# A delta-rule recurrence with a smaller state layout and one update for each pair of batches

### What does this kernel compute?

```python
def step(state, inp):                      # 16 heads, state 16 x 16 for each head and batch
    q_t, k_t, v_t, a_t, b_t = inp
    state = a_t[..., None, None] * state
    stored = jnp.einsum('bhij,bhj->bhi', state, k_t)
    delta = b_t[..., None] * (v_t - stored)
    state = state + jnp.einsum('bhi,bhj->bhij', delta, k_t)
    o_t = jnp.einsum('bhij,bhj->bhi', state, q_t)
    return (state, o_t)
...
_, outs = jax.lax.scan(step, state0, (qT, kT, vT, aT, bT))
```

### What was edited?

`state` and `s_dec` lose the axis `r` (two groups a tile), so each holds 64 elements a batch and partition instead of 128. The reads are issued for each of the four row groups (32 rows, 32 columns, a PSUM bank for each group) instead of two 64-row matmuls of 64 columns. `xo` is formed for each pair of batches on its own 64 partitions, with a semaphore for each pair. The writes no longer place their result in a column block of their own group, and the memset of those PSUM columns, with the two waits ahead of it, is gone.

```diff
-        state, s_at = view(at - NT * 4 * NH, [B, 2, 2, 2, DH])
-        s_dec, s_at = view(s_at, [B, 2, 2, 2, DH])
+        state, s_at = view(at - NT * 4 * NH, [B, 2, 2, DH])
+        s_dec, s_at = view(s_at, [B, 2, 2, DH])
...
-        xo_ok = sem("xo_ok")
+        xo_ok = [sem("xo_ok0"), sem("xo_ok1")]
...
# GpSimd
-                            ins = pool.tensor_tensor(s_dec[:, b].rearrange("p a r e x -> p (a r) e x"), state[:, b].rearrange("p a r e x -> p (a r) e x"),
-                                                     f.unsqueeze(1).unsqueeze(3).broadcast_to([P, 4, 2, DH]), ALU.mult)
+                            ins = pool.tensor_tensor(s_dec[:, b], state[:, b], f.unsqueeze(1).unsqueeze(3).broadcast_to([P, 2, 2, DH]), ALU.mult)
...
# ScalarE
-                    act.wait_ge(xo_ok, 2 * t + 1)
+                    act.wait_ge(xo_ok[0], 2 * t + 1)
+                    act.wait_ge(xo_ok[1], 2 * t + 1)
...
# TensorE
                         pe.wait_ge(s_ok[g], n + 1)
-                        for rr in range(2):
-                            rows = slice(64 * rr, 64 * rr + 64)
+                        for r in range(4):
                             for hh in range(2):
                                 for b in (2 * g, 2 * g + 1):
-                                    mm = pe.matmul(four_heads(ps[32 * b:32 * b + 32, rr, 0:P], hh),
-                                                   wq_t5[rows, t, hh, par, b, :], state[rows, b, :, :, hh, :],
+                                    mm = pe.matmul(ps[32 * b:32 * b + 32, r, 32 * hh:32 * hh + 32],
+                                                   wq_t5[32 * r:32 * r + 32, t, hh, par, b, :], state[32 * r:32 * r + 32, b, :, hh, :],
                                                    start=True, stop=True, skip_group_check=True)
                         mm.then_inc(r_mm[g], 1)
                     for g in range(2) if n < 2 * NT - 1 else ():
-                        pe.wait_ge(xo_ok, n + 1)
+                        pe.wait_ge(xo_ok[g], n + 1)
...
-                                    mm = pe.matmul(own_block(ps[32 * r:32 * r + 32, 4 + b, 0:P], r, hh),
+                                    mm = pe.matmul(halves(ps[32 * r:32 * r + 32, 4 + b, 0:64])[:, :, hh, :],
...
# VectorE
-                dve.wait_ge(wq_act, NT)
-                dve.wait_ge(wq_dve, NT // 2)
-                step(dve.memset(ps[:, 4:8, 0:P], 0.0))
...
-                    dve.wait_ge(r_mm[0], n + 1)
-                    dve.wait_ge(r_mm[1], n + 1)
-                    if t >= 2:
-                        dve.wait_ge(comb_ok, t - 1)
-                    dve.scalar_tensor_tensor(out=xo[:, n % 4, :].rearrange("p (r x) -> p r x", r=2),
-                                             in0=u_tok[:, t, :].rearrange("p (r x) -> p r x", r=2),
-                                             scalar=half_mask[:, par:par + 1], in1=ps[:, 0:2, 0:P], op0=ALU.mult, op1=ALU.add
-                                             ).then_inc(xo_ok, 1)
+                    for g in range(2):
+
+                        own = slice(64 * g, 64 * g + 64)
+                        dve.wait_ge(r_mm[g], n + 1)
+                        if t >= 2:
+                            dve.wait_ge(comb_ok, t - 1)
+                        dve.scalar_tensor_tensor(out=xo[own, n % 4, :].rearrange("p (r x) -> p r x", r=4),
+                                                 in0=u_tok[own, t, :].rearrange("p (r x) -> p r x", r=4),
+                                                 scalar=half_mask[own, par:par + 1], in1=ps[own, 0:4, 0:64], op0=ALU.mult, op1=ALU.add
+                                                 ).then_inc(xo_ok[g], 1)
...
-                                out=state[:, bs, a_half].rearrange("p b r e x -> p b (r e x)"), in0=ps[:, 4 + 2 * g:6 + 2 * g, 64 * a_half:64 * a_half + 64],
-                                scalar=half_mask[:, a_half:a_half + 1], in1=s_dec[:, bs, a_half].rearrange("p b r e x -> p b (r e x)"),
+                                out=state[:, bs, a_half].rearrange("p b e x -> p b (e x)"), in0=ps[:, 4 + 2 * g:6 + 2 * g, 32 * a_half:32 * a_half + 32],
+                                scalar=half_mask[:, a_half:a_half + 1], in1=s_dec[:, bs, a_half].rearrange("p b e x -> p b (e x)"),
                                 op0=ALU.mult, op1=ALU.add)
```

More of the change, by code:

```diff
@@ L184, in build @@
         rnorm, at = view(at, [NT, 2 * NH])
-        state, s_at = view(at - NT * 4 * NH, [B, 2, 2, 2, DH])
-        s_dec, s_at = view(s_at, [B, 2, 2, 2, DH])
-        assert s_at <= at, s_at
+        state, s_at = view(at - NT * 4 * NH, [B, 2, 2, DH])
+        s_dec, s_at = view(s_at, [B, 2, 2, DH])
         dt_bias, at = view(at, [NH])
@@ L1507, in _, with halves @@
                 pe.wait_ge(wq_dve, NT // 2)
[L1509 to L1515, removed]
+                def halves(v):
+                    return v.rearrange("p (a e x) -> p a e x", a=2, e=2)
                 for n in range(2 * NT):
@@ L1541, in _ @@
                         mm.then_inc(s_mm[g], 1)
-                pe.wait_ge(xo_ok, 2 * NT)
+                pe.wait_ge(xo_ok[0], 2 * NT)
+                pe.wait_ge(xo_ok[1], 2 * NT)
                 for t in range(NT):
@@ L1976, in _ @@
                             ins = dve.scalar_tensor_tensor(
-                                out=state[:, bs, a_half].rearrange("p b r e x -> p b (r e x)"), in0=ps[:, 4 + 2 * g:6 + 2 * g, 64 * a_half:64 * a_half + 64],
-                                scalar=half_mask[:, a_half:a_half + 1], in1=s_dec[:, bs, a_half].rearrange("p b r e x -> p b (r e x)"),
+                                out=state[:, bs, a_half].rearrange("p b e x -> p b (e x)"), in0=ps[:, 4 + 2 * g:6 + 2 * g, 32 * a_half:32 * a_half + 32],
+                                scalar=half_mask[:, a_half:a_half + 1], in1=s_dec[:, bs, a_half].rearrange("p b e x -> p b (e x)"),
                                 op0=ALU.mult, op1=ALU.add)
                         ins.then_inc(s_ok[g], 1)
-                dve.wait_ge(xo_ok, 2 * NT)
+                dve.wait_ge(xo_ok[0], 2 * NT)
+                dve.wait_ge(xo_ok[1], 2 * NT)
                 combine(NT - 1)
```

### Where does the old version spend its time?

The page is one execution under the profiler, slowest core; times in us unless marked ns, Lnnn a source line. Parts: engine busy times, 40 slices in busy tenths (PEclk is TensorE's granted clock), DMA queues, the critical chain, the costliest instruction groups (busy, mean ns, idle before and its releaser), DMA issues. The chain is left out here.

```text
span 1361.2 us, 32103 instructions
## 1 busy us (share of the span) xinstructions
PE 1188.3 (87%) x13844; PEld 752.9 (55%) x13844; DVE 744.7 (55%) x1562; ACT 541.2 (40%) x941; POOL 335.6 (25%) x433
## 2 busy tenths in 40 slices
PE   7988999989889999999888776766767699999998
PEld 5654222322222225668363564555555599999997
DVE  4366999779879801322759685466445721212121
ACT  2213778667567772221655632322211211111111
POOL 3214100554730304001132501265200240000100
PEclk9989999989889999997959575555555899999999
DMA  9862201201200015100000000000003459988882
GB/s 330 224 178 88 86 33 36 57 21 28 65 21 24 28 36 192 38 0 0 0 3 0 3 3 2 4 4 4 4 4 136 148 216 392 347 305 294 287 301 79
DMA packets 71112, 136.91 MB, mean 101 GB/s; under 512 B 9337, under 2 KB 44988, under 8 KB 65084
## 3 DMA queue, kind: packets, MB, share of 16 engines
q1 hardware_dynamic: 67100, 122.50, 27.0%
q0 software_dynamic: 3872, 12.37, 2.4%
HBM read 108.53 MB, written 27.17 MB: 100 GB/s over the span
## 5 line engine op out<-in xcount | busy, mean ns | idle before, releaser
L1690 DVE TENSOR_REDUCE arena<-ps 128x1 f32<-128x512 f32 x512 | 326.9, 684 | 60.5 <-PE ps L1216 58.1
L957 ACT ACTIVATE arena<-ps 128x1024 f32<-128x1024 f32 x256 | 247.9, 1022 | 75.1 <-PE ps L1275 74.9
L1635 PEld LDWEIGHTS ps<-arena 128*128 128x128 f32 x1472 | 167.8, 192 | 3.0 <-issue 1.2
L1635 PE MATMUL ps<-arena 128*128 128x128 f32 x1472 | 168.2, 274 | 1.3 <-issue 0.9
L1288 PE MATMUL ps<-arena 128*32 128x512 f32 x1024 | 138.4, 613 | 0.6 <-ACT arena L957 0.6
L1275 PE MATMUL ps<-arena 98*128 98x512 bf16 (+1 forms) x512 | 136.8, 388 | 0.8 <-ACT arena L957 0.5
L1216 PE MATMUL ps<-arena 64*128 64x512 bf16 (+2 forms) x512 | 117.8, 394 | 9.2 <-DMA arena<-q_rest 5.4
L1216 PEld LDWEIGHTS ps<-arena 64*128 64x128 bf16 (+2 forms) x512 | 28.9, 93 | 160.3 <-DVE arena L1690 132.3
L1143 ACT ACTIVATE arena<-ps 128x256 f32<-128x256 f32 x92 | 35.3, 384 | 204.6 <-PE ps L1635 204.6
L2079 DVE TENSOR_TENSOR arena<-ps,arena 128x256 f32<-128x256 f32 x92 | 39.1, 425 | 138.0 <-ACT arena L1143 138.0
L699 POOL TENSOR_TENSOR rstd<-var_eps,minus_half 128x1 f32<-128x1 f32 x64 | 38.6, 604 | 245.9 <-DVE var_eps L1676 245.9
(11 more groups left out here) (248 smaller groups left out, 1683.8 us busy)
## 6 DMA issues: line engine op xcount, KB each, us to landing
arena<-in_ew SPq DMA_DIRECT2D x23, 2048.0 KB, 8.4
arena<-in_ew SPq DMA_DIRECT2D x23, 1024.0 KB, 11.4
arena<-in_x_t SPq DMA_DIRECT2D x4, 2048.0 KB, 14.3
xs_dram<-arena POOLq DMA_DIRECT2D x1, 5911.0 KB, 20.8
arena<-xs_dram SPq DMA_DIRECT2D x1, 4626.0 KB, 24.0
q_main<-arena SPq DMA_DIRECT2D x8, 512.0 KB, 6.0
arena<-q_main SPq DMA_DIRECT2D x8, 512.0 KB, 7.1
av_dram<-arena SPq DMA_DIRECT2D x16, 256.0 KB, 2.0
```

Of the source, the lines that this page charges most:

```text
L957: act.activation(prob[:, n % 2, 2 * g:2 * g + 2, :], ps[:, 2 * g:2 * g + 2, :], ACT.Exp, scale=DH ** -0.5).then_inc(exp_out, 1)
L1635: mm = pe.matmul(ps[:, m, (2 * half + i) * ET:(2 * half + i + 1) * ET], ew1[:, slot, c, col:col + P], xst[:, t % 2, c, :], start=(c == 0), ...
L1690: dve.tensor_reduce(mxq[:, m % 2, half, qt, c:c + 1], ps[:, bank, :], AX.X, ALU.max).then_inc(max_out, 1)
```

### How fast was the old version?

| | |
|---|---|
| Time, median of 3 runs | 1361.52 us (1359.64 to 1363.19) |
| Profiled execution, its own time | 1363.19 us |
| Its span | 1361.2 us |
| PE busy in the span | 1188.3 us, 87% |
| DVE busy | 744.7 us, 55% |
| ACT busy | 541.2 us, 40% |
| POOL busy | 335.6 us, 25% |

### What happened to the run time?

Run time went up by 0.8%.

The changed kernel takes 1372.31 us (median of 4 runs, 1369.77 to 1374.64) against 1361.32 us before (1359.64 to 1363.19) in the same comparison: a ratio of 1.008, 95% interval 1.0056 to 1.0103. It is slower by about 11 us, where 10.5 us less were forecast. The profiled execution took 1369.11 us, its span is 1367.1 us.

The account below looks back on a forecast made before the run. A chain of reads, xo update, writes and state update was taken to bound the recurrence, no engine being full. About 11 us of step gains plus 0.5 for the memset, less 1 for semaphore gaps, gave 10.5 less: 1351 us, range 1345 to 1360.

Parts of the forecast that it names:

- the state update would shorten from 342 to about 272 ns: State update of the recurrence: operands fall from 128 to 64 elements a partition, shortening a pair by about 0.14 us.
- the reads, twice as many and half as wide, would take as long as before: Reads of the recurrence: twice as many 32x32 matmuls of half the columns, the phase staying at about 1.19 us.
- the first half of xo would start early: Split xo: first half starts about 0.8 us after the first read, not 1.33; pair 0's writes begin about 0.5 us earlier.
- The sum for the steps: Recurrence: 16 plain steps less 0.55 us each and 15 combine steps less 0.15 us each, about 11 us.
- The way to be slower that was named: Recurrence: both pairs' reads finish together, adding 15.4 us of VectorE work against about 9 saved; 1368 us; chance of slower 0.08.

### Why was the prediction wrong?

The change made the kernel slower, 1372.31 us against 1361.32, a ratio of 1.008 (1.0056 to 1.0103), where 10.5 us less were forecast. The cause is the number of TensorE instructions. The 32-row reads raise a step of the recurrence from 192 to 256 matmul and weight-load records, and TensorE is supplied with them in blocks of 256, one in 3.75 us on average (29 of them from 869.37 to 978.01 us of the changed kernel's trace). A step of 256 records thus takes 3.75 us, while the steps before took 3.20 and, with the combine in the first half, 3.67. The recurrence grew from 104.8 to 116.7 us, and 30.6 us of it are pauses of TensorE that the profile puts down to issue.

Three runs carry this, each against the reading that the split update was at fault. With one update for each pair of batches put alone on the kernel before, at 192 records a step, the pauses were all but absent (0.5 us in all) and the kernel took 1353.5 us beside 1359.32. With 64 records of matmuls that nothing reads added to each step of the kernel before, and nothing else, it took 1366.7 us beside the same 1359.32, and the pauses appeared at the same place in the writes. With 64 such records added to each step of the changed kernel, 320 a step, the recurrence took 144.1 us in the single run; that is 27.4 us over the changed kernel, where the supply foretold 29. By 256 records the stage took 3.70 us in the changed kernel and 3.67 in this one.

The Trainium skill, "Runtime: NRT & Kernel Launch", section "Instruction fetch mechanics", says that instructions are refilled in 16 KiB blocks of 256. The traces agree: 2048 more records made 8 more packets on the instruction queue, each of 16,384 bytes in the trace. The same section says that this fetch is hidden because instructions are dispatched more slowly than they are filled in. That does not hold in this stage. The writes' 64 weight loads and 64 matmuls start within about 0.9 us, 7 ns a record, while a block in 3.75 us supplies one in 14.6 ns; the measurement decides.

Point by point:

- That the state update would shorten from 342 to about 272 ns was right: it measured 280 ns on the mean of 124.
- That the reads, twice as many and half as wide, would take as long as before was right in time and wrong in what was counted. They took 1.03 us where they had taken 1.19. But the length of a burst is not the cost of its instructions. This is the step that failed: the prediction priced the added records by how fast 64 of them run when they are at hand, so its sum has them at nothing, with no term for how many arrive in a step. What the sum had at nothing measured 30.6 us of pauses, and turned the forecast fall into a rise of 11.9 us in the stage.
- That the first half of xo would start early was right: 0.68 us after the first read (0.8 was forecast), with the writes of pair 0 at 1.20 us instead of 1.86. The early start was then lost in the pause: with xo joined again, one update for all four batches, the changed kernel took 1369.51 us, and its ratio to the kernel before, 1.0043 to 1.0083, overlaps that of the change itself, 1.0056 to 1.0103; its pauses shrank from 30.6 to 12.9 us.
- The sum for the steps (0.55 us less in each of 16 plain steps, 0.15 in each of 15 with the combine of two xo blocks) was half right. With the split update alone, the plain step fell by 0.59 us, to 2.61, where 0.55 was forecast with the small state. The combine step did not gain 0.15 us; it lost 0.12 in the first half and 0.19 in the second, where the kernel before takes 3.20 us for it and not the 3.67 that was read from two steps of the first half and used for all. 16 plain steps less 0.59 and 15 combine steps more by about 0.15 come to 7 us, and the stage shortened by 6.5.
- The way to be slower that was named, reads of both pairs finishing together so that the second xo costs its full length, did not occur; the xo pair ran in 0.99 us while the writes had begun.

The trace before held the warning. In the two stages around the recurrence, TensorE paused for issue, by 0.3 to 1.6 us, about once in each unit of 128 matmul records and their weight loads, at a place that moved by 5 to 11 records from unit to unit. From the end of one pause to the end of the next it was 3.6 to 4.3 us there. At 192 records in 3.20 us, or 256 in 4.27, the recurrence lay at the slow end of that, and the change took it below: 256 records in the 2.65 us that were forecast for a plain step.

The packets on the instruction queue show where the time of a block goes. In the changed kernel TensorE resumed 2.20 to 2.97 us after a packet had started, and the next packet started 1.03 to 1.70 us after TensorE had resumed; a packet took 0.90 to 1.44 us. So the transfer is about a third of the 3.75 us, and in the rest the queue moves nothing. That TensorE waits for this very packet is read from the order of the events, which is the same at every pause. With packets of up to 1.05 us TensorE resumed after 2.20 to 2.43 us, with longer ones after 2.49 to 2.97. The writes resumed after about 3.46, 3.74 or 4.02 us, more often 3.46 with the joint xo (16 of 29 times, 6 of 29 in the changed kernel), and this makes the recurrence of the changed kernel's trace 3.6 us longer than that with the joint xo.

What stays open: what the time ahead of a packet and behind it is made of, and why the whole comes in steps of about 0.28 us. Nor was the small state tried with 64-row reads, or the changed reads with fewer instructions.

### What carries over to other kernels?

Count the matmul and weight-load records that TensorE must take in each turn of a tight loop, and compare records per microsecond with the densest stretch of the same trace that pauses for "issue"; here 256 in 3.75 us was the limit. Splitting a matmul into smaller tiles can keep or even shorten its burst and still lose, since it doubles the instructions. If a pause keeps its distance in records and not its place in the program, add idle records: the cost then shows without touching the data path.

### What did the runs show of the hardware?

- TensorE's pauses come once in 256 records, whatever these do, and end every 3.3 to 4.0 us while the loop demands more (changed kernel, joint xo, and 320 records a step). During the recurrence the data queues are idle and the DMA share is 0.02, so the supply is this slow without any load beside it.
- The queue is idle for most of the time of a block. A block of 256 is one packet of 16,384 bytes that takes 0.88 to 1.46 us, and the next one starts only 1.03 to 1.70 us after TensorE has resumed (98 pauses in the same three kernels), wherever in the program the pause stands.
- Below that demand the pauses are all but gone, 0.5 us in the stage. With the split xo alone a step of 192 records took 3.11 us on average (31 steps from 865.52 to 961.94 us), which is 256 in 4.15 us, and the time went down with the chain.
- Two combine instructions of VectorE took 1.37 us in the first half of the kernel before and 0.88 in the second. Only in the first half does GpSimd run its 128x256 product (L864, 0.73 us) beside them. In the changed kernel the two overlap by 0.27 us only (909.48 to 909.75), and the two combines took 0.95 us. The traces show the coincidence; no run was made to separate the two.
